# Sparse graph attention on eight cores: which row a slot without a neighbour gathers

## What was changed

A constant column, made once per partition p, holds the row 32 p (p times N / 128, N = 4096); another one, for tile H, holds 1024 + 8 p. A slot without a neighbour now gets the row of its own partition's column. The one VectorE instruction that wrote the index becomes two, the first of which writes the spare row where nothing was found and 0 elsewhere, the second the larger of that and what was found; where two tiles share slots, the larger of the two found values is taken first, by a third instruction.

```diff
+                nc.vector.tensor_scalar(spare_rows[:], part[:], N // P, None, ALU.mult).then_inc(spare_rows_made, 1)
+                nc.vector.tensor_scalar(heavy_spare_rows[:], part[:], POSITIONS // P, POSITIONS, ALU.mult, ALU.add
+                                        ).then_inc(spare_rows_made, 1)
...
-            def rows_at(slots, found_a, found_b):
-                nc.vector.scalar_tensor_tensor(index[:, slice(*slots)], found_a, 0.0, found_b, ALU.max, ALU.max
-                                               ).then_inc(index_made, 1)
+            def rows_at(slots, found_a, found_b=None, least=0.0, spare=spare_rows):
+
+                cols = slice(*slots)
+                count = rows_count[0] = rows_count[0] + 1
+                if found_b is not None:
+                    nc.vector.tensor_tensor(found_either[:, cols], found_a, found_b, ALU.max).then_inc(either_made, 1)
+                    either_count[0] += 1
+                    dve.wait_ge(either_made, either_count[0])
+                    found_a = found_either[:, cols]
+                dve.wait_ge(spare_rows_made, 2)
+                nc.vector.scalar_tensor_tensor(row_if_none[:, cols], found_a, least,
+                                               spare[:].broadcast_to([P, slots[1] - slots[0]]), ALU.is_lt, ALU.mult
+                                               ).then_inc(row_if_none_made, 1)
+                dve.wait_ge(row_if_none_made, count)
+                nc.vector.tensor_tensor(index[:, cols], found_a, row_if_none[:, cols], ALU.max).then_inc(index_made, 1)
...
-                nc.vector.tensor_scalar(index[:, slice(*TILES[H].near)], in_slots(H), float(POSITIONS), None, ALU.max
-                                        ).then_inc(index_made, 1)
+                rows_at(TILES[H].near, in_slots(H), None, float(POSITIONS), heavy_spare_rows)
...
-                    rows_at((r.near[0], SHARED_AB[0]), in_slots(A)[:, 0:n], in_slots(A)[:, 0:n])
+                    rows_at((r.near[0], SHARED_AB[0]), in_slots(A)[:, 0:n])
```

More of the change, by code:

```diff
@@ L193, in graph_layer @@
         index = sb("index", [P, SLOTS], U32)
+        found_either = sb("found_either", [P, SLOTS])
+        row_if_none = sb("row_if_none", [P, SLOTS])
+        spare_rows = sb("spare_rows", [P, 1])
+        heavy_spare_rows = sb("heavy_spare_rows", [P, 1])
         own_edges_sb = sb("own_edges_sb", [P, len(TILES)], I32)
@@ L317, in graph_layer @@
         value_bias_kept = sem("value_bias_kept")
+        either_made = sem("either_made")
+        row_if_none_made = sem("row_if_none_made")
+        spare_rows_made = sem("spare_rows_made")
         stat6_made = sem("stat6_made")
@@ L1182, in in_slots @@
                 return found[t][:, 0:slots] if t in (H, A, C) else found[t][:, slots - 1::-1]
-            def rows_at(slots, found_a, found_b):
-                nc.vector.scalar_tensor_tensor(index[:, slice(*slots)], found_a, 0.0, found_b, ALU.max, ALU.max
-                                               ).then_inc(index_made, 1)
+            def rows_at(slots, found_a, found_b=None, least=0.0, spare=spare_rows):
[12 more added lines that the diff above has]
+                nc.vector.tensor_tensor(index[:, cols], found_a, row_if_none[:, cols], ALU.max).then_inc(index_made, 1)
+            rows_count, either_count = [0], [0]
             def note_bias(t, least):
@@ L1237, in search @@
                     rows_at(SHARED_AB, in_slots(A)[:, n:], in_slots(B)[:, 0:m])
-                    rows_at((SHARED_AB[1], r.near[1]), in_slots(B)[:, m:], in_slots(B)[:, m:])
+                    rows_at((SHARED_AB[1], r.near[1]), in_slots(B)[:, m:])
                 elif t == C:
                     n = SHARED_CE[0] - r.near[0]
-                    rows_at((r.near[0], SHARED_CE[0]), in_slots(C)[:, 0:n], in_slots(C)[:, 0:n])
+                    rows_at((r.near[0], SHARED_CE[0]), in_slots(C)[:, 0:n])
                 else:
@@ L1244, in search @@
                     rows_at(SHARED_CE, in_slots(C)[:, n:], in_slots(E)[:, 0:m])
-                    rows_at((SHARED_CE[1], r.near[1]), in_slots(E)[:, m:], in_slots(E)[:, m:])
+                    rows_at((SHARED_CE[1], r.near[1]), in_slots(E)[:, m:])
                 note_bias(t, 0.0)
```

## The computation

```python
_w = (1.0 + jnp.arange(4096)) ** (-0.5)
_w = _w / _w.mean()
_pij = jnp.clip(0.000976562 * _w[:, None] * _w[None, :], 0.0, 1.0)
adj = (uniform(4096, 4096) < _pij) | eye(4096)
...
qkv = layer_norm(x, g1, be1) @ w_qkv
scores = jnp.einsum('nhd,mhd->hnm', q, k) * SCALE
scores = jnp.where(mask, scores, -jnp.inf)
attn = jax.nn.softmax(scores, axis=-1)
out = jnp.einsum('hnm,mhd->nhd', attn, v).reshape(n, DIM)
x = x + out @ w_proj + b_proj
h2 = layer_norm(x, g2, be2)
ff = jax.nn.gelu(h2 @ w1 + b1) @ w2 + b2
return x + ff
```

## Where the time went without the edit

| what | us |
|---|---|
| time, median of 3 runs | 199.24 (197.47 to 200.05) |
| the profiled execution's own time | 198.49 |
| its span on the slowest core (core 7) | 196.6 |
| spans of the 8 cores | 192.5 to 196.6 |
| VectorE busy | 75.8 |
| VectorE idle until gathered keys and values land (3 times) | 41.9 |
| ScalarE idle until adjacency rows land (6 times) | 43.7 |
| GpSimd idle until an index is made (3 times) | 57.5 |
| first gather from `keys_values` starts at | 51.2 |
| last index made at | 140.2 |

### One profiled run, no edit

One profiled execution on the slowest core, in us unless ns is written; L12 is line 12 of the kernel. 1 busy time (PEld: TensorE's weight loads), 2 busy tenths in 40 slices (PEclk: granted clock), 3 DMA queues, 4 the chain that ended last, 5 costly groups with the idle time before them and its releaser, 6 DMA issues. The chain is left out here.

```text
span 196.6 us, 1477 instructions; the slowest of 8 cores (192.5 to 196.6 us)
## 1 busy us (share of the span) xinstructions
PE 91.6 (47%) x418; PEld 64.8 (33%) x418; DVE 75.8 (39%) x248; ACT 54.5 (28%) x117; POOL 55.3 (28%) x99
## 2 busy tenths in 40 slices
PE   7599900698601000780000090008007995987591
PEld 2368700276501000270000020002007973876381
DVE  5769300469080302340000414082894017961300
ACT  3399900358932121300301200000010004610430
POOL 7987400000487800027710003000387300000000
PEclk9999985579965555579555555555855797599858
DMA  6899999825899989999999997600099870000001
GB/s 140 206 308 174 143 167 148 337 119 217 218 254 233 189 133 139 117 117 111 120 74 53 47 68 85 109 28 0 4 63 41 43 72 18 3 5 22 0 2 37
DMA packets 8510, 21.45 MB, mean 109 GB/s; under 512 B 1713, under 2 KB 4146, under 8 KB 7474
## 3 DMA queue, kind: packets, MB, share of 16 engines
q0 software_dynamic: 2000, 5.25, 41.4%
q1 hardware_dynamic: 6498, 16.07, 26.3%
HBM read 16.85 MB, written 4.46 MB: 108 GB/s over the span
## 5 line engine op out<-in xcount | busy, mean ns | idle before, releaser
L595 POOL DMA_INDIRECT kv<-keys_values,index x35 | 35.8, 1024 | 95.0 <-DVE index L1185 57.5
L700 PE MATMUL ps_c<-position,ones_half 1*128 1x512 f16 x8 | 4.7, 591 | 72.6 <-DVE others L1161 47.2
L700 PEld LDWEIGHTS ps_c<-position,ones_half 1*128 1x128 f16 x8 | 0.8, 98 | 75.4 <-issue 75.4
L991 ACT ACTIVATE nonzero<-adj_sb 128x2048 bf16<-128x2048 uint32 x6 | 11.5, 1909 | 43.7 <-DMA adj_sb<-in_own_adj 43.7
L686 PE MATMUL ps_kv<-w_centred,x_t 128*128 128x256 f32 (+1 forms) x86 | 21.7, 396 | 1.1 <-ACT x_t L958 0.9
L1297 DVE TENSOR_TENSOR stage<-kv,queries 128x1024 f32<-128x1024 f32 (+1 forms) x3 | 3.5, 1181 | 41.9 <-DMA kv<-keys_values,index 41.9
L686 PEld LDWEIGHTS ps_kv<-w_centred,x_t 128*128 128x128 f32 x86 | 15.8, 193 | 4.2 <-ACT x_t L958 1.1
L973 ACT ACTIVATE stage<-ps_kv,rstd 128x256 f32<-128x256 f32 x28 | 11.0, 473 | 13.2 <-DMA keys_values<-stage 12.7
L1219 DVE MAX8 cand<-ps_c 128x8 int32<-128x128 f32 (+1 forms) x14 | 5.9, 462 | 16.3 <-PE ps_c L714 8.6
L590 POOL DMA_INDIRECT x_raw<-in_table,index x10 | 10.8, 1080 | 2.4 <-issue 2.4
L996 ACT ACTIVATE stage<-s_msk 128x184 f32<-128x184 f32 x1 | 0.4, 356 | 33.6 <-DVE s_msk L1324 33.6
(11 more groups left out here) (200 smaller groups left out, 183.3 us busy)
## 6 DMA issues: line engine op xcount, KB each, us to landing
adj_sb<-in_own_adj SPq DMA_DIRECT2D x8, 1024.0 KB, 21.3
keys_values<-stage SPq DMA_DIRECT2D x7, 512.0 KB, 17.3
x_sb<-in_table SPq DMA_DIRECT2D x8, 256.0 KB, 7.2
kv<-keys_values,index POOLq DMA_INDIRECT x35, 18.7
keys_values<-kv SPq DMA_DIRECT2D x4, 128.0 KB, 8.7
w_sb<-in_w SPq DMA_DIRECT2D x2, 256.0 KB
kv<-in_heavy_adj SPq DMA_DIRECT2D x1, 256.0 KB, 2.9
out<-x SPq DMA_DIRECT2D x2, 128.0 KB, 2.0
```

The source lines that it names most:

```text
L595: pool.indirect_dma_start(kv[:, j, :], None, kv_dram, bass.IndirectOffsetOnAxis(ap=index[:, j:j + 1], axis=0)).then_inc(kv_in[n], 16)
L700: nc.tensor.matmul(ps_c[:, cols], ones_half[:], position[:, cols], start=True, stop=False)
L991: nc.scalar.activation(nonzero[s % 2][:, cols], adj_sb[s % 2][:, cols].bitcast(U32), ACT.Sign).then_inc(marked[s], 1)
```

## Measured

Run time went down by 19.0%.

The kernel takes 162.25 us (median of 10 runs, 159.18 to 165.61) against 199.14 us for the kernel before (10 runs, 197.47 to 200.98): a ratio of 0.810, 95% interval 0.804 to 0.816. In some runs the cores of one die are a little slower than the others, and every ratio here is taken from the fast runs alone, while a median is that of all runs. The profiled execution took 160.69 us; its span on the slowest core, now core 1, is 157.9 us. The spans of the eight cores lie between 151.2 and 157.9 us.

What follows compares the result with a forecast made beforehand. The prediction took the kernel's middle to be bound by transfers of key and value gathers, slowed mainly by one shared row: 199.2 - 40 (waits) + 3 (adjacency loads) + 2 (added VectorE work) = 164 us, range 152 to 184 us.

Steps and rivals of the forecast that it cites:

- GpSimd's issue: Middle of the kernel: one gather of 128 rows issued each 1.22 us, claimed not to hold the gathers; transfers do.
- The second wait of VectorE: Middle of the kernel: VectorE idle 23.45 us before products until gathered key and value rows land; claimed to go entirely.
- The third: Middle of the kernel: VectorE idle 7.75 us before products until gathered rows land; some 2 us claimed to stay.
- The first wait: Middle of the kernel: VectorE idle 10.66 us before products until gathered key and value rows land; claimed to go entirely.
- The term for all three waits: Middle of the kernel: VectorE's idle times of 10.66, 23.45 and 7.75 us before products, claimed to shrink by 40 us.
- the adjacency loads as the next limit: Loads sharing the gathers' DMA engines: should come earlier too, but may limit next; 3 us given back.
- The start: First 40 us, where the heavy rows' gathers run: some of the stall may go; no size in the sum.
- The added VectorE work: Each index: one more VectorE instruction and wait, two where tiles share slots; about 2 us, nearly all on the path.
- The second half: After the last index: 56 us of VectorE and TensorE work, claimed to stay.
- The strongest way to the other side: Gathers stay slow despite spread rows: nothing gained, 2 us stay, 201 us; chance of within 2% 0.14.
- the gathers are slow in themselves: Gathers slow by small rows and descriptors made on the chip; nothing gained, 201 us; chance of within 2% 0.14.
- evenly spaced spare rows hit the same part of the memory again: Spare rows' even stride makes gathers collide in memory; nothing gained, 201 us; chance of within 2% 0.14.

## Afterwards

### Why the prediction was right, and where its sum was off

The prediction was 164 us, and 162.25 us was measured. Its cause is the right one, and shown: most slots have no neighbour (61% of those gathered from the keys and values, counted from the reference's inputs with the kernel's slots), and before the change all of them read one row, and such reads were served slowly. With the new instructions kept and the shared row put back, the kernel took 200.17 us against 162.25 us with the spread rows: the values in the index alone make 38 us. Why memory or the DMA engines serve repeated reads of one row so slowly, no run shows.

Point by point:

- GpSimd's issue was said not to hold the gathers, the transfers were. Right: the time of a packet on the gathers' queue fell from 0.65 to 0.16 us at the same 2000 packets and 5.25 MB, while the issue stayed at 1.22 us for each gather.
- The second wait of VectorE, 23.45 us, was to go, and went. The third, 7.75 us, was to leave 2 us, and left 2.70 us.
- The first wait, 10.66 us, was to go as well, and didn't: 9.47 us are left. This is the step that failed. It put this wait down to the shared row like the second, and took for granted that a gather lands soon after its issue once the row is no longer shared. But the products wait here for the first six gathers alone, and few of their slots lack a neighbour: counted from the reference's inputs, 13 of 128 in five of them and about 40 in the sixth, against 67 to 128 in the eight gathers of the second wait. From the start of the first gather to the end of this wait it took 26.0 us before and 23.3 us after. And while these gathers ran, the 16 engines also moved adjacency rows: they were full until the wait ended, at 294 GB/s from 44 to 61.5 us (share 0.98) and at 344 GB/s from there to 67.3 us (share 1.01), 7.1 MB in all, of which the gathers' queue moved 1.6 MB and the plain queue 5.6 MB. That the adjacency loads kept this wait is read from the trace; no run took them away. The term for all three waits was 40 us, and it measured 29.7 us (41.9 less 12.2).
- 3 us were given back for the adjacency loads as the next limit. By the trace that limit is real and stands behind the 9.47 us that are left of the first wait; as a separate term, on top of a wait that is gone, it was not seen.
- The start was left out of the sum and named as a chance. It is worth 7.2 us in the profile: the first gather of keys and values starts at 43.96 us and not at 51.18 us. With tile H alone (the slots of the 13 heaviest tokens, gathered first) put back on one row the kernel took 169.96 us, its first gather of keys and values started at 51.13 us, and an adjacency half and a store were waited for by 12.44 and 12.99 us again.
- The added VectorE work was put at 2 us. With the shared row put back the new instructions cost 1.6 us (0.8%, between 0.4% and 1.2% of the time).
- The second half was to stay at 56 us, and took 54.8 us.

So the total fits because a term of the waits that was 10 us too large met a start that was 7 us too small, and the 3 us held back for the loads. That these cancelled to within 2 us was luck. The mechanism carried the forecast, the split between the stages less so.

The strongest way to the other side had two parts. One was that the gathers are slow in themselves, by their small rows. The rows are as small as before, and a packet takes a quarter of the time. The Trainium skill, "DMA: Bandwidth & Descriptors", section "Why small descriptors are slow (HBM only)", puts the fixed cost of a packet at some 3 cycles beside one cycle for each 32 bytes. By that, as an estimate from the page, even a packet of a single row of 1 KB would lose only 3 in 35 cycles, about 9%, and the packets of this queue hold 2.6 KB on average (5.25 MB over 2000). The factor of 4 that went with the shared row can't be that, and the traces agree. The other part was that evenly spaced spare rows hit the same part of the memory again. At 32 KB, with all 128 rows of their own, the queue shows 0.16 us for a packet, and with 1 KB between the rows 0.15 us. The same page, section "Latency and other measured facts", reports plain copies slowed to half of the full rate when the rows of the partitions lie 4 MiB apart; no run here has such a distance, and sixteen rows 256 KB apart showed no such loss (0.16 us for a packet, 161.17 us for the kernel).

### What to carry to other kernels

Padding indices of a gather should not all name one row. A masked slot costs a read like any other, and if many partitions of a gather read the same row, the reads are served slowly and hold up the loads and stores that share the DMA engines too. One row for each partition is enough, and sixteen rows in all were nearly enough; the index costs one or two small VectorE instructions more. Where a DMA share near 1 comes with a low rate in GB/s (61 GB/s at a share of 1.01 in the kernel before, 294 GB/s at 0.98 in a stretch of the changed one), look at where the descriptors point before looking at their size.

### What the runs showed of the hardware

Gathers of rows of 1 KB, with some 61% of the descriptors on one and the same row, made a packet of the queue take 0.65 us on average in place of 0.16 us with spread rows; with row 2085 as the shared one in place of row 0 it was 0.54 us. In VectorE's timeline before the change eight gathers, 1024 rows, landed in the 17.7 us between the ends of its second and third wait, 17 ns for each row over all engines; about two thirds of these rows were the shared one, by the count from the inputs, so a read of the shared row may have cost more than that. Sharing by eight partitions costs next to nothing for a packet on average (0.16 us, against 0.15 us with 128 adjacent rows in the same session), though a store beside tile H's gathers was waited for by 6.60 us in that run; sharing by all partitions with another row for each slot still costs 0.46 us for a packet.

A slow gather is paid for by others: with tile H's ten gathers of 64 KB on one row, a store to `keys_values` in the same stretch kept ScalarE waiting for 12.99 us; with their rows spread, no core's ScalarE waited for such a store for more than 3.32 us.
